# Attention values as the stationary operand, exponentials as the moving one, in three fp32r terms

## The edit

V is kept as two fp32r parts (hi, lo), without its bias, and is the stationary operand with 32 columns; the transposed exponentials, as two fp32r parts too, move with 256 and 128 columns. Three terms are summed (hi hi, lo hi, hi lo), so a head has six fp32r matmuls instead of three fp32 ones, and the output comes with the head's 32 channels on partitions and the tokens along the row. The row sums are no longer a column of the product: the two exponentials of a head write them through an accumulator. VectorE inverts all sums of a row at once, GpSimd spreads the inverses over 512 channels, and TensorE turns those where it turned the attention output before (AT0, AT1). VectorE then multiplies, and the bias of V is added behind that, by ScalarE for the hi part and by VectorE for the lo part. VectorE makes the lo part of ET for every head. The outputs of two heads share a bank O, and ScalarE and VectorE copy the pairs in turn. To make room, cin, rows and K's unstacked parts are kept once instead of twice.

```diff
-        cin = [sb(f"cin{p}", [P, TPB, D]) for p in range(2)]
+        cin = [sb("cin", [P, TPB, D])] * 2
...
-        V = [sb(f"V{p}", [P, TPB, HEADS, VW]) for p in range(2)]
+        V = [sb(f"V{p}", [P, TPB, 2, HEADS, DH], F32R) for p in range(2)]
         E = [sb(f"E{p}", [P, 3 * P]) for p in range(2)]
-        ET = [sb(f"ET{p}", [P, 3 * P]) for p in range(2)]
+        ET = {s: [sb(f"ET_{s}{p}", [P, 3 * P], F32R) for p in range(2)] for s in ("hi", "lo")}
         least = [sb(f"least{p}", [P, 2]) for p in range(2)]
-        attn = [sb(f"attn{p}", [P, TPB, D]) for p in range(2)]
-        rsum = sb("rsum", [P, TPB * HPB])
-        rows = [sb(f"rows{p}", [P, TPB, ROW]) for p in range(2)]
+        attn = [sb(f"attn{p}", [P, KB, SEQ]) for p in range(2)]
+        now = sb("now", [P, D])
+        e_sum = [sb(f"e_sum{p}", [P, TPB, HEADS]) for p in range(2)]
+        e_inv = sb("e_inv", [P, TPB, HEADS])
+        e_wide = sb("e_wide", [P, TPB, HEADS, DH])
+        rows = [sb("rows", [P, TPB, ROW])] * 2
...
+                    wait_filled(sp, i + 1, "CT1")
+                    sp.sem_inc(waited)
                     sp.dma_start(cin[p][:], c_v[i + 2]).then_inc(c_in[p], 16)
...
+                    pool.wait_ge(sums_inv, i)
+                    if exists(i - 2):
+                        wait_filled(pool, i - 2, "AT1")
+                    pool.sem_inc(waited)
+                    pool.tensor_copy(e_wide[:], e_inv[:, :, :, None].to_broadcast([P, TPB, HEADS, DH])).then_inc(
+                        sums_wide, 1)
...
             def exp_head(n, e):
 
+                i, h = divmod(n, HEADS)
                 act.wait_ge(least_done, n + 1)
-                act.activation(E[e][:, 0:P], E[e][:, 0:P], ACT.Exp, bias=least[e][:, 0:1], scale=-1.0)
-                act.activation(E[e][:, P:3 * P], E[e][:, P:3 * P], ACT.Exp, bias=least[e][:, 1:2],
-                               scale=-1.0).then_inc(e_done, 1)
+                if h == 0 and i >= 2:
+                    act.wait_ge(sums_inv, i - 1)
+                act.activation(E[e][:, 0:P], E[e][:, 0:P], ACT.Exp, bias=least[e][:, 0:1], scale=-1.0,
+                               accum_out=e_sum[i % 2][:, 0, h:h + 1])
+                act.activation(E[e][:, P:3 * P], E[e][:, P:3 * P], ACT.Exp, bias=least[e][:, 1:2], scale=-1.0,
+                               accum_out=e_sum[i % 2][:, 1, h:h + 1]).then_inc(e_done, 1)
+
+            def keep_pair(i, p, pair):
+
+                act.wait_ge(pv_done, HEADS * i + 2 * pair + 2)
+                wait(act, attn_set, 2 * (i - 2) + pair // HPB + 1)
+                for a in range(2):
+                    j = (2 * pair + a) % HPB
+                    ins = act.activation(attn[p][j * DH:(j + 1) * DH, 2 * pair // HPB, :],
+                                         O[pair % 2][0:DH, a * SEQ:(a + 1) * SEQ], ACT.Copy)
+                ins.then_inc(kept[pair % 2], 1)
...
+                if what in ("V0", "V1"):
+                    t = int(what[-1])
+                    act.wait_ge(filled[bank], n)
+                    if t == 0 and exists(b - 2):
+                        act.wait_ge(pv_done, HEADS * (b - 1))
+                    act.activation(V[q][:, t, 0, :, :], w[:, :].rearrange("p (h v) -> p h v", v=DH),
+                                   ACT.Copy).then_inc(v_hi, 1)
+                if what in ("AT0", "AT1"):
+                    f = int(what[-1])
+                    k = 2 * f
+                    if what == "AT0" and exists(i - 2):
+                        wait_filled(act, i - 2, "O1")
+                    act.wait_ge(attn_set, 2 * (i - 1) + f + 1)
+                    for c in range(2):
+                        ins = act.activation(aT[0][:, k + c, :], now[:, c * SEQ:(c + 1) * SEQ], ACT.Identity,
+                                             bias=bv[:, k + c:k + c + 1])
+                    ins.then_inc(a_hi, 1)
...
+                    if to is QT:
+                        wait(act, q_stacked[k // 2], STACKED * row)
+                    else:
+                        wait(act, k_stacked[0], STACKED * (row + k // 2))
+                        wait(act, k_stacked[1], STACKED * row)
...
                         act.wait_ge(t_done, g + 1)
                         wait(act, pv_done, g - 1)
-                        act.activation(ET[n % 2][:], PT[n % 2][:, 0:3 * P], ACT.Copy).then_inc(et_done, 1)
+                        act.activation(ET["hi"][n % 2][:], PT[n % 2][:, 0:3 * P], ACT.Copy).then_inc(et_done, 1)
                         if n + 1 < HEADS or "P" in stages(i):
                             exp_head(g + 1, (n + 1) % 2)
+                        if n % 4 == 2:
+                            keep_pair(i, p, n // 2 - 1)
...
-            def normalise_group(g, p, fb):
-
-                o = O[fb % 2][:, 0:TPB * HPB * VW].rearrange("p (t h v) -> p t h v", t=TPB, v=VW)
-                flat = O[fb % 2][:, 0:TPB * HPB * VW].rearrange("p (g v) -> p g v", v=VW)
-                dve.wait_ge(pv_done, HPB * (g + 1))
-                dve.reciprocal(rsum[:, :], flat[:, :, DH]).then_inc(sums_inv, 1)
-                dve.wait_ge(sums_inv, g + 1)
-                inv = rsum[:, :].rearrange("p (t h) -> p t h", t=TPB)[:, :, :, None].to_broadcast([P, TPB, HPB, DH])
-                dve.tensor_tensor(attn[p][:, :, fb * P:(fb + 1) * P].rearrange("p t (h v) -> p t h v", v=DH),
-                                  o[:, :, :, 0:DH], inv, ALU.mult).then_inc(norm_done, 1)
+            def low_part(g, e):
+
+                dve.wait_ge(et_done, g + 1)
+                dve.sem_inc(waited)
+                dve.tensor_tensor(ET["lo"][e][:], PT[e][:, 0:3 * P], ET["hi"][e][:].bitcast(F32),
+                                  ALU.subtract).then_inc(el_done, 1)
+
+            def keep_pair(i, p, pair):
+
+                dve.wait_ge(pv_done, HEADS * i + 2 * pair + 2)
+                wait(dve, attn_set, 2 * (i - 2) + pair // HPB + 1)
+                dve.sem_inc(waited)
+                for a in range(2):
+                    j = (2 * pair + a) % HPB
+                    ins = dve.tensor_copy(attn[p][j * DH:(j + 1) * DH, 2 * pair // HPB, :],
+                                          O[pair % 2][0:DH, a * SEQ:(a + 1) * SEQ])
+                ins.then_inc(kept[pair % 2], 1)
+
+            def invert_sums(i, p):
+
+                dve.wait_ge(e_done, HEADS * (i + 1))
+                wait(dve, sums_wide, i)
+                dve.sem_inc(waited)
+                dve.reciprocal(e_inv[:].rearrange("p t h -> p (t h)"),
+                               e_sum[p][:].rearrange("p t h -> p (t h)")).then_inc(sums_inv, 1)
...
+                if what in ("AT0", "AT1"):
                     f = int(what[-1])
                     k = 2 * f
-                    to, s_hi = {"X": (xnT, x_hi), "C": (cT, c_hi), "A": (aT, a_hi)}[what[0]]
-                    row = i - 1 if what[0] == "A" else b
-                    dve.wait_ge(s_hi, 2 * row + f + 1)
+                    dve.wait_ge(filled[bank], n)
+                    dve.wait_ge(kept[0], HPB * i)
+                    dve.wait_ge(kept[1], HPB * i)
+                    wait(dve, a_ready, 2 * (i - 1) + f)
+                    dve.sem_inc(waited)
+                    dve.tensor_tensor(now[:].rearrange("p (k s) -> p k s", k=2), attn[q][:, k:k + 2, :], two,
+                                      ALU.mult).then_inc(attn_set, 1)
+                    dve.wait_ge(a_hi, 2 * (i - 1) + f + 1)
+                    dve.wait_ge(attn_set, 2 * (i - 1) + f + 1)
+                    dve.sem_inc(drained[bank])
+                    for c in range(2):
+                        ins = dve.scalar_tensor_tensor(out=aT[1][:, k + c, :], in0=now[:, c * SEQ:(c + 1) * SEQ],
+                                                       scalar=bv[:, k + c:k + c + 1],
+                                                       in1=aT[0][:, k + c, :].bitcast(F32), op0=ALU.add,
+                                                       op1=ALU.subtract)
+                    ins.then_inc(a_ready, 1)
...
                 if what in ("V0", "V1"):
                     t = int(what[-1])
-                    if t == 0 and exists(b - 2):
-                        dve.wait_ge(pv_done, HEADS * (b - 1))
-                    dve.wait_ge(filled[bank], n)
-                    dve.tensor_tensor(V[q][:, t, :, 0:DH], w[:, :].rearrange("p (h v) -> p h v", v=DH),
-                                      bv[:, :].rearrange("p (h v) -> p h v", v=DH), ALU.add).then_inc(drained[bank], 1)
+                    dve.wait_ge(v_hi, TPB * b + t + 1)
+                    dve.tensor_tensor(V[q][:, t, 1, :, :], w[:, :].rearrange("p (h v) -> p h v", v=DH),
+                                      V[q][:, t, 0, :, :].bitcast(F32), ALU.subtract).then_inc(drained[bank], 1)
...
                             masked_scores(g + 1, (n + 1) % 2)
-                        if n % HPB == 1 and n > 1:
-                            normalise_group(i * KB + n // HPB - 1, p, n // HPB - 1)
+                        low_part(g, n % 2)
```

(116 more changed lines are left out.)

7 lines of the change are left out of this document (2 added, 5 removed).

## The computation

```python
# x: (16, 256, 512); 16 heads of 32
def xattn(query, key, value):            # query = layernorm(x), key = value = ctx
    Q, K, V = proj(query, wq, bq), proj(key, wk, bk), proj(value, wv, bv)
    scores = einsum('bhqd,bhkd->bhqk', Q, K) / sqrt(32)
    scores = where(causal, scores, -inf)
    attn = softmax(scores, axis=-1)
    out = einsum('bhqk,bhkd->bhqd', attn, V)
    return merge_heads(out) @ wo.T + bo
x = x + tanh(g_xattn) * xattn(layernorm(x), ctx, ctx)
# 8 experts, each takes the 1024 tokens that score it highest
x = x + tanh(g_ffn) * ffn(layernorm(x))
```

## Baseline

| | before |
|---|---|
| median of 3 runs | 2295.03 us (2292.36 to 2297.18) |
| profiled execution | 2293.07 us |
| its span | 2291.3 us |
| TensorE matmul busy | 2164.1 us, 94% |
| VectorE busy | 1413.9 us, 62% |
| ScalarE busy | 1242.6 us, 54% |
| 250 to 400 us of the span: PE / DVE / ACT busy | 149.53 / 81.21 / 93.78 us of 150 |

### Profiler output for the unedited kernel

How to read it: one execution, slowest core, us unless ns; L and a number is a source line. 1 busy time by engine, 2 the same in 40 slices (tenths; PEclk the granted TensorE clock), 3 DMA queues, 4 the chain that set the end, 5 groups by cost and what they waited for, 6 DMA issues and landing times. The chain is left out here.

```text
span 2291.3 us, 37284 instructions
## 1 busy us (share of the span) xinstructions
PE 2164.1 (94%) x12247; PEld 1870.8 (82%) x12247; DVE 1413.9 (62%) x3437; ACT 1242.6 (54%) x2349; POOL 411.0 (18%) x375
## 2 busy tenths in 40 slices
PE   5999999999999952899999999999999999999997
PEld 5999999999999941788788888888888888788886
DVE  3455545555455456767767767757757757757654
ACT  3566666665666522546546546546546546546543
POOL 1122332223322121002012012102102102102102
PEclk9899999999999965999999999999999999999999
DMA  4345434454444311124334334234334324324314
GB/s 156 91 112 143 118 112 121 119 141 121 112 119 118 97 66 47 60 92 115 89 102 115 84 102 123 76 102 125 77 100 124 82 94 125 91 88 122 97 51 97
DMA packets 147728, 236.26 MB, mean 103 GB/s; under 512 B 21312, under 2 KB 54224, under 8 KB 147536
## 3 DMA queue, kind: packets, MB, share of 16 engines
q1 hardware_dynamic: 132304, 198.72, 29.3%
q0 software_dynamic: 14656, 34.37, 7.8%
q10 hardware_dynamic: 576, 0.79, 0.1%
HBM read 149.77 MB, written 33.69 MB: 80 GB/s over the span
## 5 line engine op out<-in xcount | busy, mean ns | idle before, releaser
L1784 PE MATMUL bank<-w_hi,h_hi 128*128 128x512 f32 x1024 | 401.5, 392 | 3.1 <-DVE w_lo L1555 3.1
L1784 PE MATMUL bank<-w_hi,h_lo 128*128 128x512 f32 x1024 | 398.6, 389 | 0.0
L1784 PE MATMUL bank<-w_lo,h_hi 128*128 128x512 f32 x1024 | 398.5, 389 | 0.0
L1774 PE MATMUL bank<-x_hi,w_hi 128*128 128x512 f32 x896 | 355.2, 396 | 12.9 <-DVE x_lo L1494 7.8
L1774 PE MATMUL bank<-x_hi,w_lo 128*128 128x512 f32 x896 | 350.0, 391 | 0.0
L1774 PE MATMUL bank<-x_lo,w_hi 128*128 128x512 f32 x896 | 349.6, 390 | 0.0
L504 DVE CUSTOM_DVE_ANT_0 E<-bank,mask 128x128 f32<-128x128 f32 (+1 forms) x512 | 162.2, 354 | 209.3 <-PE bank L663 207.4
L476 ACT ACTIVATE ET<-bank 128x384 f32<-128x384 f32 x256 | 124.4, 486 | 202.7 <-PE bank L672 202.6
L1784 PEld LDWEIGHTS bank<-w_hi,h_hi 128*128 128x128 f32 x1024 | 192.3, 188 | 44.6 <-DVE h_lo L1563 5.1
L1784 PEld LDWEIGHTS bank<-w_hi,h_lo 128*128 128x128 f32 x1024 | 192.2, 188 | 40.1
L1784 PEld LDWEIGHTS bank<-w_lo,h_hi 128*128 128x128 f32 x1024 | 192.4, 188 | 38.8
(11 more groups left out here) (232 smaller groups left out, 4640.0 us busy)
## 6 DMA issues: line engine op xcount, KB each, us to landing
w_raw<-in_L_ffn_W SPq DMA_DIRECT2D x256, 256.0 KB, 2.7
w_raw<-in_L_ffn_W SPq DMA_DIRECT2D x64, 512.0 KB, 4.9
K_stacked<-KT_hi SPq DMA_DIRECT2D x256, 64.0 KB, 2.4
Q_stacked<-QT_hi SPq DMA_DIRECT2D x248, 64.0 KB, 2.0
token_rows<-rows SPq DMA_DIRECT2D x16, 520.0 KB, 3.0
xin<-in_x SPq DMA_DIRECT2D x16, 512.0 KB, 3.7
cin<-in_ctx SPq DMA_DIRECT2D x16, 512.0 KB, 4.6
K_stacked<-KT_lo SPq DMA_DIRECT2D x128, 64.0 KB, 2.4
```

Of the source, the lines that this page charges most:

```text
L1774: ins = pe.matmul(ACC[at][:, :], l[:, k, :], r[:, x, k, :], start=(at in OPEN and i == 0), stop=(i == 5), skip_group_check=True)
L1784: return pe.matmul((R, Q)[th][t][:, :], x[s % RING][:, cols], w[s % RING][:, :], start=(m == 0 and n == 0), stop=(m == HB - 1 and n == 2))
```

## Timing with the edit

New time over old: 1.0367, so slower.

The change makes the kernel slower: 2378.24 us (median of 4 runs, 2377.35 to 2381.47) against 2294.38 us before, a ratio of 1.0367 with a 95% interval of 1.0349 to 1.0385, or 84 us.

A forecast was written before the change was run, and what follows sets the result against it. The prediction took TensorE to bound the attention phase. A chain of 2.0 to 2.5 us plus 0.5 elsewhere, less 0.1 to 0.8 gain, left about 1.8 us a step, 27 us over 15 steps: 2322 us, range 2292 to 2352.

The forecast's parts named there:

- The chain through heads 4 to 6: Multiply, bias, subtractions for AT0 and AT1 delay masking; exponentials and transposes come 2.0 to 2.5 us late a step.
- VectorE's and ScalarE's busy time would fit into a step: Attention phase: 37 and 41 us busy in a step of 48; averages fit, but AT0 and AT1 do not.
- The sum: Attention steps: chain 2.0 to 2.5 us, 0.5 elsewhere, less 0.1 to 0.8 gain: 1.8 a step, 27 over 15.
- 0.5 us a step for everything outside heads 4 to 6: Lateness elsewhere in a step than the chain through heads 4 to 6: some 0.5 us.
- the slack, under a microsecond a head: Attention phase: ScalarE waits 0.75 us a head for transposes, so ScalarE and VectorE have under a microsecond of slack.
- TensorE was the limit, and the product brings it almost nothing: Attention phase: new product 0.54 us for 0.59; TensorE gains 0.1 us a step, 12 us at most.
- The way to the other side: Fills hide the waits of AT0 and AT1, product saves 0.05 us over 256 heads: 2283 us; chance of faster 0.16.

The follow-up runs named there:

- run 55: Not a follow-up run: part of the phrase "the others run 55 to 65% busy", which tells how busy the other engines are; no kernel or time belongs to it.

## Looking back

### Why the prediction was wrong

The side was forecast right, slower, and so was the place; the size was not: 2322 us with a range to 2352, measured 2378.

The main cause of the 84 us is work that the change put on VectorE and ScalarE between one head's exponentials and the next: the lo part of the exponentials of each head, and the tail of the division (multiply, add the bias, subtract) that the output projection waits for. With the lo parts left out the kernel took 2339.3 us, with the tail put back to one copy and one subtraction 2338.8 us, with both 2309.2 us, against 2378.2 with the change and 2294.4 before. That is 39 us each alone and 69 us together. Together they give less than their sum because heads 5 and 6 of a step, 9.33 us in the changed kernel, are then down to 5.84 us, next to the 5.74 us they took before, when TensorE never paused in them: there is no more to gain there. TensorE, which had no hole before, gained next to nothing by the new product and waited.

A step is the work on one batch row, 16 heads. TensorE turns the inverted row sums (AT0 and AT1) in its heads 4 and 5 and begins the output projection (O0) in head 6; VectorE and ScalarE have to finish AT0 and AT1 in between. Point by point:

- **The chain through heads 4 to 6 costs 2.0 to 2.5 us.** This step failed by its size: the mechanism was right, but heads 5 and 6 cost 3.59 us. The lo part of the exponentials went into the sum as 0.5 us of work, as it is (0.555), but not its wait: in the changed kernel VectorE stands 1.03 us for ScalarE's copy ahead of it, and the copy of a pair (0.85 us) and K's lo part (0.69 us) come before the multiplication, which begins 2.6 us after the end of AT0's transposes (341.21 against 338.58). With the lo parts left out the two heads took 7.63 us, 1.70 us less.
- **VectorE's and ScalarE's busy time would fit into a step, and only AT0 and AT1 would cost.** The busy time was forecast at 37 and 41 us a step and came to 37.1 and 36.9; the second half failed. The sum took 0.5 us a step for everything outside heads 4 to 6, and heads 0 to 3 alone cost 1.69 us: head 0 0.66, head 1 0.10, head 2 0.30, head 3 0.63. With the lo parts left out head 2 takes 2.97 us and head 3 3.54 in place of 3.69. Head 0 stays at 4.14 to 4.17 us in every kernel measured here, 3.48 before; what it shows in the trace is that V's hi part on ScalarE (0.57 us) stands ahead of the router's exponential, for which VectorE waits 0.88 us, and behind that come V's lo part and the next masking. No run took this apart, so it is read and not shown. The forecast also read the slack, under a microsecond a head, from one wait of ScalarE alone; by the busy times before, ScalarE was idle for 1.1 us a head and VectorE for 1.4. Idle time was there, and the waits between the engines cost all the same.
- **The sum and what it left out.** The terms give 1.7 to 2.9 us a step with 2.3 in the middle, and the forecast took 1.8. The 15 steps were right: from the first scores to the last the phase takes 72.6 us more. But 6.7 us ahead of them and 3.9 us between the last scores and the experts went in at nothing. What makes these 10.6 us is open.
- **TensorE was the limit, and the product brings it almost nothing.** Right. The forecast was 0.1 us a step, with 0.05 us a head saved and 0.08 us lost where a fill begins with transposes (nine fills by its count; by the kernel's list eight and one that begins with the router's product). The product takes 0.61 us for 0.59. The heads without transposes went from 2.62 to 2.53 us (head 11), those with transposes did not gain (head 4: 3.07 and 3.07), and heads 7 to 15 give back 0.36 us a step together.
- **The way to the other side**, that the fills would hide these waits: nothing of it; TensorE's idle time in 450 us rose from 1.5 to 32.3 us.

After the result my reading was that the order did it: VectorE stands in its wait for the bias, and gives the bank back and masks only behind it. The profile names this release as the cause of 15.4 us of TensorE's idle time in 450 us. With the release moved ahead of the wait the kernel took 2391.2 us, and with the two subtractions put behind the next masking as well 2380.3 us. The wait went to the exponentials of head 6 in one and to the output projection in the other. In steps at full clock the first edit gave 0.05 us and the second 0.6 us; in the other steps the granted clock fell to half in the output projection, which cost 1.3 us or more each time. So the order is the smaller part, and only taking work out gave the time back.

What stays open: the last 15 us (2309.2 against 2294.4). With both parts left out the first scores still start 7.6 us later than before the change, and the steps are 0.89 us longer: head 0 (0.67 us) and head 3 (0.45 us) less the product's gain. V's split, the accumulators (two reads of 0.188 us a head on ScalarE), the copies of the pairs and the buffers that are kept once instead of twice were not tried one by one. For those buffers the list of waits from 250 to 700 us shows no wait of TensorE, VectorE or ScalarE for a transfer.

### What to carry to other kernels

When one engine is full and the others run 55 to 65% busy, as here before the change, ask of each added instruction not whether its busy time fits but what it waits for and what stands behind it in its queue: here 0.555 us of subtraction a head cost 39 us although its engine was never full. The largest wait in the list names the last link of a chain; moved away here, it turned up at the next consumers (15.4 us at the bank became 7.2 there, 12.4 at the exponentials and 8.6 at the output projection). And when two orders of the same work are compared, look at the granted clock of the steps first. Before a change saves a few hundredths on the full engine, count the hops between engines that it adds to the shortest deadline in the schedule.

### What the runs showed of the hardware

A GpSimd addition shut VectorE out. A subtraction of two SBUF tensors of 128x256 took 1.58 us where it met a GpSimd addition of 2.40 us, and 0.41 us in the run in which that addition was made sooner; the same in every step. It ended at 334.1 us, some 0.3 us behind the addition's end at 333.8 us. By the Trainium skill, "SBUF — State Buffer", section "Who interferes with whom", a VectorE instruction with two SBUF inputs contends with a GpSimd instruction that reads SBUF, and the one that comes second blocks; the trace agrees, as the subtraction came second (332.53 against 331.44). Taking it away gave nothing back here (2382.9 us for 2378.2), as VectorE then waited elsewhere.

TensorE's clock falls inside a phase that looks full. In the changed kernel:

```profile
394.00:396.00 2.00, 0.36 (x3) 0.36 (x4) 0.82 (x2) 1.28 (x3) 0.00 (x0) 0.96 0.38 100
396.00:397.00 1.00, 1.00 (x6) 1.00 (x6) 1.00 (x5) 0.00 (x0) 0.00 (x0) 0.50 1.09 328
397.00:398.00 1.00, 1.00 (x7) 1.00 (x6) 1.00 (x4) 0.86 (x4) 0.00 (x0) 0.50 1.00 385
```

After 1.93 us of waiting the granted clock is at half (1.2 GHz) for some 3 us, and matmuls of 256 columns follow at 0.21 us instead of 0.12. The same wait of 1.92 us one step earlier (up to 343.03 us) was followed by no fall; in 6 of 12 steps there is one. The Trainium skill, "TensorE: Matmul & The Clock Gate", section "What's actually happening", says that the throttled state is the default and that activity releases it; the rows fit. In the changed kernel the fall was hidden: the step above takes 6.57 + 2.77 = 9.34 us for heads 5 and 6, one without it 5.12 + 4.18 = 9.30, and over heads 5 to 8 the two kinds differ by 0.25 us at most. With the bank of AT0 and AT1 given back sooner the fall came on the output projection and cost 1.3 to 1.9 us in 9 of 12 steps, enough for that kernel's 13 us.

An accumulator on ScalarE is an instruction of its own, 0.188 us behind each exponential. They overlap: from the start of the second exponential to that of the next instruction it is 0.49 us, 0.40 us without one, so 0.18 us a head shows for the two.
